# An attention layer on 8 cores: the work ahead of the scores in another order, and slices of x and Wq as two blocks

**Profile.** How to read it: one execution, slowest core, us unless ns; L and a number is a source line. 1 busy time by engine, 2 the same in 40 slices (tenths; PEclk the granted TensorE clock), 3 DMA queues, 4 the chain that set the end, 5 groups by cost and what they waited for, 6 DMA issues and landing times.

```text
span 254.3 us, 2562 instructions; the slowest of 8 cores (231.6 to 254.3 us)
## 1 busy us (share of the span) xinstructions
PE 246.6 (97%) x1004; PEld 205.6 (81%) x1004; DVE 194.5 (76%) x212; ACT 116.8 (46%) x131; POOL 14.1 (6%) x15
## 2 busy tenths in 40 slices
PE   8999799999999999999999999999999999999991
PEld 8788588888888888888888888888888888888881
DVE  3689978684599777777787999977788999844764
ACT  3276676442356444443320865444444555530321
POOL 0003300000000000000000002200000000005022
PEclk9999998888888888888888888888889999999998
DMA  6999960009998819290400745052322000000013
GB/s 147 314 319 319 343 220 0 4 0 277 300 322 278 281 52 256 73 300 12 165 0 0 191 152 155 2 163 57 110 74 92 0 0 3 0 0 0 3 46 119
DMA packets 10429, 32.74 MB, mean 129 GB/s; under 512 B 817, under 2 KB 1201, under 8 KB 8370
## 3 DMA queue, kind: packets, MB, share of 16 engines
q1 hardware_dynamic: 10274, 32.45, 41.0%
q10 hardware_dynamic: 144, 0.13, 0.2%
HBM read 31.53 MB, written 1.05 MB: 128 GB/s over the span
## 4 chain that ended last, share of the span: by engine, by line
PE 91%; DVE 4%; POOL 2%; ACT 1%; issue 1%; POOLq 0%; DVEq 0%; ACTq 0%
PE bank L256 28%; PE bank L257 28%; PE bank L258 28%; PE bank L269 2%; POOL r_rows L499 2%; PE bank L277 1%; DVE q_l L550 1%; PE bank L285 1%; PE bank L281 1%; DVE q_bk L567 1%; DVE wk_l L521 0%; PE bank L266 0%; ACT bank L398 0%; DVE y L727 0%; DVE q_bk L563 0%
## 5 line engine op out<-in xcount | busy, mean ns | idle before, releaser
L256 PE MATMUL bank<-qp_h,hi 128*128 128x512 f32 x128 | 55.2, 431 | 1.6 <-DVE qp_l L574 1.6
L257 PE MATMUL bank<-qp_l,hi 128*128 128x512 f32 x128 | 55.2, 431 | 0.0
L258 PE MATMUL bank<-qp_h,lo 128*128 128x512 f32 x128 | 55.2, 431 | 0.0
L256 PE MATMUL bank<-p_h,hi 128*128 128x512 f32 x128 | 52.6, 411 | 0.0
L257 PE MATMUL bank<-p_l,hi 128*128 128x512 f32 x128 | 52.6, 411 | 0.0
L258 PE MATMUL bank<-p_h,lo 128*128 128x512 f32 x128 | 52.6, 411 | 0.0
L521 DVE TENSOR_TENSOR lo<-raw,hi 128x1024 fp32r<-128x1024 f32 x34 | 43.3, 1278 | 0.1
L444 ACT ACTIVATE mag<-t_s 128x1024 f32<-128x1024 f32 (+1 forms) x17 | 17.2, 1011 | 47.8 <-DVE t_s L585 47.8
L385 ACT ACTIVATE hi<-raw 128x1024 fp32r<-128x1024 f32 x34 | 35.3, 1045 | 5.8 <-DMA raw<-keyT_in 5.8
L585 DVE TENSOR_TENSOR t_s<-bank,adj_s 128x1024 f32<-128x1024 f32 (+1 forms) x17 | 19.7, 1161 | 23.5 <-PE bank L258 17.1
L460 ACT ACTIVATE p_h<-t_s 128x1024 fp32r<-128x1024 f32 (+1 forms) x17 | 17.2, 1009 | 40.2 <-PE bank L258 40.2
(11 more groups left out here) (94 smaller groups left out, 244.8 us busy)
## 6 DMA issues: line engine op xcount, KB each, us to landing
raw<-keyT_in SPq DMA_DIRECT2D x8, 1024.0 KB, 10.3
adj_s<-adj_in SPq DMA_DIRECT2D x8, 1024.0 KB, 8.1
raw<-value_in SPq DMA_DIRECT2D x8, 1024.0 KB, 6.1
xw_s<-xw_in SPq DMA_DIRECT2D x3, 512.0 KB, 7.7
wk_s<-Wk_in SPq DMA_DIRECT2D x4, 256.0 KB, 10.0
raw<-WmT_in SPq DMA_DIRECT2D x1, 1024.0 KB, 18.4
raw<-Wv_in SPq DMA_DIRECT2D x1, 1024.0 KB, 8.1
y<-x_in SPq DMA_DIRECT2D x1, 1024.0 KB, 5.8
```

The source lines that it names most:

```text
L256: pe.matmul(dst, ah, bh, start=start, stop=False, skip_group_check=True)
L257: pe.matmul(dst, ah, bl, start=False, stop=False, skip_group_check=True)
L258: return pe.matmul(dst, al, bh, start=False, stop=stop, skip_group_check=True)
```

**Starting point.**

| what | value |
|---|---|
| time, median of 2 runs | 256.51 us (256.28 to 256.74) |
| the profiled execution's own time | 256.11 us |
| its span on the slowest core, core 5 | 254.3 us |
| spans of cores 0, 1, 4, 5; their mean granted clock | 253.6 to 254.3 us; 0.876 to 0.879 |
| spans of cores 2, 3, 6, 7; their mean granted clock | 231.6 to 232.7 us; 0.994 to 0.999 |
| TensorE busy | 246.6 us, 97% of the span |
| VectorE, ScalarE, GpSimd busy | 194.5, 116.8, 14.1 us |
| DMA | 32.74 MB, mean 129 GB/s; 323 GB/s from 17.2 to 28.2 us |
| first q' matmul, first score matmul | 17.39 us, 30.03 us |

**Task.**

```python
def _L0_gnn_ref(query, key, value, adj_matrix, Wq, bq, Wk, bk, Wv, bv, Wm, bm):
    q = query @ Wq.T + bq
    k = key @ Wk.T + bk
    v = value @ Wv.T + bv
    scale = q.shape[0] ** 0.5
    scores = jnp.einsum('nd,md->nm', q, k) / scale
    adj_scores = scores * adj_matrix
    adj_scores = jnp.where(jnp.abs(adj_scores) < 1e-05, -1000000000.0, adj_scores)
    prob = jax.nn.softmax(adj_scores, axis=-1)
    x = jnp.einsum('nm,md->nd', prob, v)
    return x @ Wm.T + bm
x = _layernorm(x + _L0_gnn_ref(x, key, value, adj, Wq, bq, Wk, bk, Wv, bv, Wm, bm), axis=-1)
```

**Change tried.** VectorE makes `q_bk` after the first two rests of q, ahead of the other rests of Wk and q. ScalarE rounds all four parts of q ahead of the last two parts of Wk. VectorE takes the first half of the second block of keys behind the rests of q'. In DRAM, a slice of x and Wq was 128 rows of 4 KB, x beside Wq; now it is two contiguous blocks of 128 rows of 2 KB, and one transfer still moves both for slices 1 to 3.

```diff
-            sp.dma_start(xt_s[:, 0], xw[0][:, 0:ROWS]).then_inc(xt0_in, 16)
-            sp.dma_start(wq_s[:, 0], xw[0][:, ROWS:]).then_inc(wq0_in, 16)
+            sp.dma_start(xt_s[:, 0], xw[0, 0]).then_inc(xt0_in, 16)
+            sp.dma_start(wq_s[:, 0], xw[0, 1]).then_inc(wq0_in, 16)
             for c in range(1, C):
-                sp.dma_start(xw_s[:, c], xw[c]).then_inc(xw_in[c - 1], 16)
+                both = xw_s[:, c].rearrange("p (t d) -> p t d", t=2)
+                sp.dma_start(both, xw[c].rearrange("t p d -> p t d")).then_inc(xw_in[c - 1], 16)
...
             act.wait_ge(bias_in, 16)
-            round_q(0)
+            for o in range(C):
+                round_q(o)
             round_wk(2)
-            round_q(1)
             round_wk(3)
-            round_q(2)
-            round_q(3)
...
+            def add_to_bias_row(o):
+                if o == 0:
+                    dve.wait_ge(bias_op, 3)
+                    dve.tensor_scalar(q_bk[:, 0], bank[:, 4], bk_scaled[:, 0:1], bq_bk_sum[:, 0:1], ALU.mult,
+                                      ALU.add).then_inc(q_bk_done, 1)
+                else:
+                    dve.wait_ge(q_hi, o + 1)
+                    dve.wait_ge(q_bk_done, o)
+                    dve.scalar_tensor_tensor(q_bk[:, o], bank[:, 4 + o], bk_scaled[:, o:o + 1], q_bk[:, o - 1],
+                                             ALU.mult, ALU.add).then_inc(q_bk_done, 1)
+
             lower_wk(0)
             lower_wk(1)
             lower_q(0)
+            lower_q(1)
+            for o in range(C):
+                add_to_bias_row(o)
             lower_wk(2)
-            lower_q(1)
+            lower_q(2)
             lower_wk(3)
-            lower_q(2)
             lower_q(3)
-
-            dve.wait_ge(bias_op, 3)
-            dve.tensor_scalar(q_bk[:, 0], bank[:, 4], bk_scaled[:, 0:1], bq_bk_sum[:, 0:1], ALU.mult,
-                              ALU.add).then_inc(q_bk_done, 1)
-            for o in range(1, C):
...
             split_pieces(0, 0)
             split_pieces(0, 1)
-            split_pieces(1, 0)
             for d in range(C):
                 dve.wait_ge(qp_hi, d + 1)
                 dve.scalar_tensor_tensor(qp_l[:, d], bank[:, d], SCALE, qp_h[:, d].bitcast(F32), ALU.mult,
                                          ALU.subtract).then_inc(qp_lo, 1)
+            split_pieces(1, 0)
             split_pieces(1, 1)
...
-            "xw": np.ascontiguousarray(np.concatenate([xT[core], WqT], axis=2)), "x": np.ascontiguousarray(x[rows]),
+            "xw": np.ascontiguousarray(np.stack([xT[core], WqT], axis=1)), "x": np.ascontiguousarray(x[rows]),
```

More of the change, by code:

```diff
@@ L555, in _ @@
             lower_q(0)
+            lower_q(1)
+            for o in range(C):
+                add_to_bias_row(o)
             lower_wk(2)
-            lower_q(1)
+            lower_q(2)
             lower_wk(3)
-            lower_q(2)
             lower_q(3)
-            dve.wait_ge(bias_op, 3)
-            dve.tensor_scalar(q_bk[:, 0], bank[:, 4], bk_scaled[:, 0:1], bq_bk_sum[:, 0:1], ALU.mult,
-                              ALU.add).then_inc(q_bk_done, 1)
-            for o in range(1, C):
-                dve.wait_ge(q_bk_done, o)
-                dve.scalar_tensor_tensor(q_bk[:, o], bank[:, 4 + o], bk_scaled[:, o:o + 1], q_bk[:, o - 1], ALU.mult,
-                                         ALU.add).then_inc(q_bk_done, 1)
             split_pieces(0, 0)
             split_pieces(0, 1)
-            split_pieces(1, 0)
             for d in range(C):
```

**Forecast.** It took TensorE as busy from end to end in the stage, except for a 1.58 us wait ahead of the first score matmul. An earlier score start gains 1.1 us, layout 0: 256.5 - 1.1 = 255.4 us, range 254.0 to 257.0.

**Effect.** The edit saved 9.1% of the run time.

The kernel after takes 232.75 us (median of 9 runs, 232.5 to 233.7), the kernel before 256.2 us in the same comparison (8 runs). The ratio is 0.909, 95% interval [0.9073, 0.9106]: 9% faster, 23.5 us. One of the 8 runs of before took 266.33 us and is left out of the ratio, since in a like run of it beside the experiments (266.71 us) four cores stood at a mean clock of 0.81 to 0.82.

What follows compares the result with a forecast made beforehand.

Steps and rivals of the forecast that it cites:

- the chain and its direction: Ahead of the first score matmul: q_bk additions end near 20.8 us, all-reduce near 25.0, first score starts at 28.9, not 30.03.
- strongest way to the other side: In the stage from q to q': all-reduce also holds the third q_lo, TensorE waits 3 us, kernel takes 257.5 us.
- a new wait of 0.4 us for the fourth rest of q: TensorE in the stage from q to q': wants the fourth q_lo at 25.4 us, which ends at 25.8.
- The end of the all-reduce: GpSimd's all-reduce over q_bk, ahead of q': ends near 25.0 us, 2.5 us earlier than before.
- The gain of the stage: From q to the first score matmul: scores start at 28.9 us instead of 30.03, a gain of 1.1 us.
- whatever the start gains passes to the end, unless the clock's fall moves: After 34 us TensorE runs without pause at a granted clock of 0.82, so the 1.1 us gain reaches the end.

**Why the prediction was wrong.**

The prediction was 255.4 us, range 254.0 to 257.0, with a chance of 0.03 for faster by over 2%. Measured were 232.75 us.

**What was right: the chain and its direction.** It said that `q_bk`, the bias sum that VectorE makes for GpSimd's all-reduce, would come earlier and let the all-reduce end near 25.0 us (measured 25.23), that Wk's fourth rest would be held inside it from 22.1 us (held from 22.23), and that the first score matmul would start near 28.9 us instead of 30.03 (28.45 on the slowest core; the two profiles are of different cores). Its strongest way to the other side was that the all-reduce would also hold the third rest of q, which reads PSUM. Nothing of that came: on core 2 of the kernel after this rest ran wholly inside the all-reduce and took 0.75 us. The Trainium skill, "SBUF — State Buffer", section "Who interferes with whom", says that a VectorE instruction with two SBUF inputs contends with a GpSimd one that reads SBUF, and that one with at most one SBUF input, outside VectorE's two-port modes, doesn't. The trace agrees: 2.07 to 2.59 us instead of 0.68 for Wk's rest on the cores where it began inside the all-reduce, and 0.74 to 0.75 us for q's rests.

**Terms off in size.** It counted a new wait of 0.4 us for the fourth rest of q, which it had ending at 25.8 us; the rest ended at 25.43 and no wait came, as Wk's fourth rest was free at 24.76, 0.47 us ahead of the end of the all-reduce, and not at its end. The end of the all-reduce came out nearly right by luck, as two errors cancelled. It was taken as 4.11 us, its length before, where some 0.86 us of it was GpSimd standing behind a split of VectorE; on core 0 it now took 3.25. Against that it started 0.9 us after `q_bk` was ready, not 0.1. The way to the other side was summed too low: 3 us of waiting within the stage would by the prediction's own figures put the first score matmul at 28.4 + 3 = 31.4 us, 1.4 us later than before, so 257.9 us and not 257.5. The gain of the stage was 1.8 us on cores whose clock hadn't fallen (232.7 to 230.9), not 1.1.

**The step that failed:** "whatever the start gains passes to the end, unless the clock's fall moves", so the gain was put at the 1.1 us by which the scores start earlier. The clock's fall was taken as part of the load, something that can move and not something that the schedule brings about. The main cause of the result is that removing TensorE's wait of 1.58 us ahead of the first score matmul removed the fall itself: 159 us at 0.81, worth 21.4 us. Three measurements show it, beside 256.39 us for the kernel before. With the wait put back into the kernel after, by making TensorE wait for all four rests of q' instead of the first, it took 256.48 us; with the wait of the kernel before filled by eight matmuls, its order and layout kept, it took 234.69; with only the layout of x and Wq changed, and the wait kept, 256.42. The new order with the old layout reached 232.92 us at best, so the layout isn't needed for the gain.

What stays open is the other direction. Of the executions whose cores are on record, with the new order, in either layout, and no wait put back, three of 27 still had cores below 0.9 (255.95, 263.94 and 266.07 us), against 23 of 24 of the kernel before. No trace of the three was kept, so it isn't known whether TensorE waited there, or whether the clock can fall without a wait.

The hint stood in the table of before: one program, the same wait, four cores at 0.876 to 0.879 and 254 us, four at 0.994 to 0.999 and 232 us. Full load doesn't force the low clock, since half of the cores ran the same load without it. The question "what came before the fall?" would have led to the only long wait of TensorE in the trace, 5 us ahead of it. A chance of, say, 0.2 for about 233 us was owed: the 232.7 us of the longest core that hadn't fallen, less the 1.1 us, plus 1.8 for the distance between time and span (256.11 and 254.3 us).

The Trainium skill, "TensorE: Matmul & The Clock Gate", section "Part 1: The HAM clock gate", states a peak-current limiter: the whole die goes to 13/16 of the clock once a third core of it runs dense matmuls, and stays there while the load lasts. By that rule before and after would both be slow and nothing would be gained. The level agrees (13/16 is 0.8125, measured 0.81). The rest doesn't here: in the kernel before two of a die's four cores fell and two didn't, the clock came back after 159 us with TensorE still busy, and in the kernel after eight busy cores keep a mean clock of 0.995 to 1.000. The measurement decides.

**What to carry to other kernels.**

Read the granted clock of every core before costing a change, and where it falls, look some microseconds back for a wait of TensorE: a wait of 1.6 us between two dense stretches cost 22 to 24 us here (21.7 us came back when it was filled, 23.7 were lost when it was put back). Such a wait is priced by what it does to the clock and not by its length. If its cause can't be moved, filling it with matmuls into an unused PSUM bank works too (234.69 against 256.39 us). Leave margin on the chain that closed it: with the new order and the old layout, an all-reduce that began 2.4 us late, just ahead of two splits of VectorE, left a wait of 0.65 us, and one that began 3.1 us late, behind them, left 2.93.

**What the hardware showed that was not expected.**

- **The fall hits pairs of cores, and not always.** Over the 24 executions of the kernel before that stand beside the experiments, 61 of 96 neighbouring pairs (0 and 1, 2 and 3, and so on) had both cores below 0.9, and in none did one core fall alone. At least one pair fell in 23 of 24. The other execution took 236.58 us, with all cores at 0.989 or above; the kernel was the same, but no trace shows its wait. So the wait makes the fall likely, not certain, and why a given pair is spared stays open.
- **The fall has a length.** On all 14 fallen cores of the three traces with falls, the clock came back after 159.0 to 159.9 us, with loads still running on some of them and over on others. The slowest executions don't fit this: in the four between 263.9 and 266.8 us whose cores are on record, two with the old order and two with the new, some cores took 255 to 265 us at mean clocks of 0.81 to 0.86, and no trace shows why.
- **What followed waits of several lengths at that place.** After 1.50 to 1.80 us: full clock at the restart, and on some cores 0.81 after 4.4 to 5.0 us. After 2.23 and 2.93 us: 0.50, from 1 us behind the restart and from the restart itself, for 3.4 and 6.0 us, then full clock, with spans of 234.6 and 236.2 us; after 2.94 us on a core of another execution with the new order and the old layout: full clock, span 233.1 us. After up to 0.65 us no core fell in a trace. None of the three cores that waited over 2 us went to 0.81, so there the longer wait was the cheaper one; three cores are too few for a rule.
- **GpSimd can be late for its first all-reduce.** It began 0.1 us after `q_bk` was ready on all eight cores of the kernel before, where that was near 23 us, and 0.1 to 3.1 us after it in the kernels where `q_bk` is ready near 21. What it does meanwhile no trace shows.
- **A split that nothing waits for can cost elsewhere.** On every core of the kernel before, the all-reduce began just behind a split of VectorE and took 4.11 us; where it began clear of one it took 3.25. As the chain to the first score matmul ran through it, these 0.86 us were half of the 1.59 us of waiting ahead of the fall.
